# A minimum with a table in place of masks, and a second layer's attention in three parts

**Profiler page.** How to read it: one execution, slowest core, us unless ns; L and a number is a source line. 1 busy time by engine, 2 the same in 40 slices (tenths; PEclk the granted TensorE clock), 3 DMA queues, 4 the chain that set the end, 5 groups by cost and what they waited for, 6 DMA issues and landing times.

```text
span 220.1 us, 3664 instructions; the slowest of 8 cores (213.8 to 220.1 us)
## 1 busy us (share of the span) xinstructions
PE 207.2 (94%) x1356; PEld 133.9 (61%) x1356; DVE 141.0 (64%) x359; ACT 124.5 (57%) x192; POOL 42.6 (19%) x52
## 2 busy tenths in 40 slices
PE   8569999899999999999999999999999899899993
PEld 8446876575566666666666755665658876543332
DVE  0836786467677867866876776566546978686012
ACT  2013755458878878779679688683701250073750
POOL 7020201213224223322422332242200000000000
PEclk9955999999999999999999999999999999999999
DMA  4798074212207303307212023010000000000000
GB/s 114 125 334 325 7 279 165 82 19 81 95 8 271 105 3 95 96 4 262 87 36 95 15 83 97 0 51 1 0 0 3 0 0 0 3 0 0 0 4 24
DMA packets 7206, 16.35 MB, mean 74 GB/s; under 512 B 899, under 2 KB 1924, under 8 KB 6676
## 3 DMA queue, kind: packets, MB, share of 16 engines
q1 hardware_dynamic: 6724, 15.50, 21.0%
q10 hardware_dynamic: 464, 0.61, 1.7%
HBM read 15.94 MB, written 0.16 MB: 73 GB/s over the span
## 4 chain that ended last, share of the span: by engine, by line
PE 87%; DVE 7%; issue 3%; DMA 2%; DVEq 0%
PE ps L1051 21%; PE ps L1027 7%; PE ps L1029 7%; PE ps L1028 7%; PE ps L1279 3%; PE ps L1118 3%; PE ps L1315 3%; PE ps L1327 3%; DMA x_in<-in_x 2%; PE ps L1156 2%; PE ps L1046 2%; PE ps L1142 2%; PE ps L1281 2%; PE ps L1115 2%; PE ps L1138 2%
## 5 line engine op out<-in xcount | busy, mean ns | idle before, releaser
L463 ACT ACTIVATE hid_f<-ps,cols 128x512 f32<-128x512 f32 x64 | 42.2, 678 | 32.3 <-PE ps L1029 32.2
L1051 PE MATMUL ps<-hid_f,w_f 128*128 128x512 f32 x98 | 51.4, 609 | 0.6 <-issue 0.5
L1027 PE MATMUL ps<-xh_t,w_l 128*128 128x512 f32 x64 | 39.8, 622 | 0.0
L398 POOL TENSOR_TENSOR w_l<-w_f,w_h 128x512 fp32r<-128x512 f32 x16 | 20.4, 1277 | 70.2 <-ACT w_h L418 70.2
L452 ACT ACT_TABLE_LOAD x26 | 33.4, 1283 | 0.5
L411 POOL TENSOR_TENSOR acc<-acc,prod 128x512 f32<-128x512 f32 x14 | 17.8, 1268 | 46.4 <-DVE prod L669 46.4
L1029 PE MATMUL ps<-xl_t,w_h 128*128 128x512 f32 x64 | 25.5, 398 | 0.0
L1028 PE MATMUL ps<-xh_t,w_h 128*128 128x512 f32 x64 | 25.5, 398 | 0.0
L1051 PEld LDWEIGHTS ps<-hid_f,w_f 128*128 128x128 f32 x98 | 17.0, 188 | 5.6 <-issue 2.5
L682 DVE TENSOR_TENSOR w_l<-w_f,w_h 128x128 fp32r<-128x128 f32 x15 | 18.7, 1248 | 0.5
L911 DVE TENSOR_REDUCE mx<-ps 128x1 f32<-128x512 f32 (+1 forms) x24 | 15.6, 686 | 5.0 <-PE ps L1281 4.5
(11 more groups left out here) (234 smaller groups left out, 332.9 us busy)
## 6 DMA issues: line engine op xcount, KB each, us to landing
w_f<-in_w SPq DMA_DIRECT2D x32, 256.0 KB, 2.9
gate_b<-gates_scratch SPq DMA_DIRECT2D x4, 1024.0 KB, 6.7
cb<-in_c_b SPq DMA_DIRECT2D x1, 960.0 KB, 10.6
wts<-in_wts SPq DMA_DIRECT2D x1, 672.0 KB
turns<-in_c_rope SPq DMA_DIRECT2D x1, 512.0 KB, 10.9
x_in<-in_x SPq DMA_DIRECT2D x1, 256.0 KB, 4.6
wt_loc<-in_wt_loc ACTq DMA_DIRECT2D x1, 256.0 KB, 5.7
wt_cls<-in_wt_cls SPq DMA_DIRECT2D x1, 256.0 KB, 10.1
```

Source lines behind the costliest of these rows:

```text
L398: g.tensor_tensor(w1_l[:, e % 2, :], w1_f[:, e % WBUF, :], w1_h[:, e % 2, :].bitcast(F32), ALU.subtract).then_inc(w1_ready, 1)
L463: ins = nc.scalar.activation(hid_f[:, u % RING, :], bank(H_BANK + u % 2), ACT.Gelu, bias=b1[:, u:u + 1])
L1027: mm(dst, w1_l[:, s % 2, fs], xh_t[:, :], start=True, stop=False)
L1051: mm(bank(Y_BANK), w2_f[:, s % WBUF, f * P:(f + 1) * P], hid_f[:, u % RING, :], start=f == 0, stop=f == FC - 1).then_inc(chunk_done, 1)
```

**Starting point.**

| | before |
|---|---|
| time, median of 3 runs | 222.8 us (222.51 to 223.09) |
| the profiled execution | 221.93 us |
| its span on the slowest core | 220.1 us |
| TensorE matmuls busy | 207.2 us (94%) |
| VectorE busy | 141.0 us (64%) |
| ScalarE busy | 124.5 us (57%) |
| GpSimd busy | 42.6 us (19%) |
| chain that ended last | PE 87%, DVE 7%, issue 3%, DMA 2% |

**Computes.**

```python
# layer 0
xn = layernorm(x)
x = x + windowed_attention(xn) + experts_ffn(xn)   # 16 heads of 8, each position sees 16 neighbours to either side;
                                                   # 16 experts, all evaluated, 4 kept by a gate; exact gelu
# layer 1
xn = layernorm(x)
q, k = rope(xn @ wq), rope(xn @ wk)                # 16 query heads, 4 key heads
scores = where(causal, q @ k.T / sqrt(8), -inf)
x = x + softmax(scores) @ v @ wo + ternary_ffn(xn)
```

**Modification.** Three things are changed together.

1. First layer: the four matmuls that add the mask to the transposed scores are gone. After the exponential VectorE takes the minimum of the 128 x 768 probabilities with a table that holds 3e38 inside the window and 0 outside of it; TensorE's weighing waits for that.
2. Second layer: slot 0 is cut into two parts by key heads (0 and 1, then 2 and 3), each with its own maxima, its own shift and four pairs; slot 1 is the third part. The product of the ternary FFN goes to another PSUM bank, and eight buffers of probabilities stand in place of four. Filling matmuls ahead of the first pair are gone.
3. The four pairs of slot 1 are issued one after the other, their weighing behind them, and the ends of both slots alternate (sum 0, sum 1, context 0, context 1, final 0, final 1), each slot in a bank of its own.

```diff
+PARTS = ((0, 0, 2), (0, 2, 4), (1, 0, 4))
+NATS = [(n, g, kv, 4 // KEYS1[n]) for n, k0, k1 in PARTS for g in range(G) for kv in range(k0, k1, 4 // KEYS1[n])]
+PAIRS = ([(p, [(2 * p + a, j) for a in range(2)]) for p in range(2) for j in range(KEYS1[0])]
+         + [(2, [((2 * k + a) % GH, k // 2) for a in range(2)]) for k in range(2 * KEYS1[1])])
-PROBS = 4
+PROBS = 8
-SMALL = ["qkv", "shift 0", "shift 1", "sum 0", "context 0", "final 0", "sum 1", "context 1", "final 1"]
+SMALL = ["qkv", "shift 0", "shift 1", "shift 2", "sum 0", "sum 1", "context 0", "context 1", "final 0", "final 1"]
...
-        FFN_BANK = T_BANK + 3
+        FFN_BANK = PV1_BANK
+        END_BANK = (SMALL_BANK, T_BANK)
...
+            def clip(u):
+
+                n = queries(u // 2)
+                dve.wait_ge(exp_done, u + 1)
+                mine = prob[:, u % 2, 0:2 * GH * n].rearrange("p (b q) -> p b q", q=n)
+                v.tensor_tensor(mine, mine, keep_k[:, band(u // 2), 0:n].unsqueeze(1).broadcast_to([P, 2 * GH, n]), ALU.min
+                                ).then_inc(clipped, 1)
...
                     split_w2(s - 1)
+                if 0 <= u < UNITS0:
+                    clip(u)
+                if s:
                     for f in SPLIT_EARLY:
                         split_hidden(s - 1, f)
...
+            for p in range(len(PARTS)):
+                for u in NATS_OF[p][1 if p else 0:]:
+                    maxima(u)
+                shift_parts(p)
+                if p + 1 < len(PARTS):
+                    maxima(NATS_OF[p + 1][0])
+                small(f"shift {p}")
...
+            for what in SMALL[-6:]:
                 small(what)
...
-                for i in range(GH):
-                    mm(quad()[:, i, 0:2 * n].rearrange("p (a q) -> p a q", a=2), identb,
-                       band_k[:, band(tile), :].rearrange("p (h q) -> p h q", h=GH)[:, 0:2, 0:n], start=True, stop=False)
...
             def weigh(u):
                 tile, half = u // 2, u % 2
-                pe.wait_ge(exp_done, u + 1)
+                pe.wait_ge(clipped, u + 1)
...
-            for u in NATS_OF[0]:
+            for u in NATS_OF[0] + NATS_OF[1][0:2]:
                 scores1(u)
...
-            keep_busy(6, SMALL_BANK)
             small("shift 0")
-            pe.wait_ge(stack1_act, 4)
-            keep_busy(5, PV1_BANK)
...
+            for q in range(KEYS1[0]):
                 scores1_t(q)
+                for u in range(10 + 2 * q, 12 + 2 * q):
                     scores1(u)
...
+            small("shift 1")
+            for q in range(KEYS1[0], 2 * KEYS1[0] - 1):
+                scores1_t(q)
+                scores1(2 * q + 10)
+                if q > KEYS1[0]:
+                    weigh1(q - KEYS1[0] - 1)
+                    weigh1(q - 1)
+                scores1(2 * q + 11)
+            scores1_t(7)
+            weigh1(2)
+            weigh1(6)
+            small("shift 2")
+            weigh1(3)
+            weigh1(7)
+            scores1_t(8)
+            scores1_t(9)
+            scores1_t(10)
+            scores1_t(11)
+            weigh1(8)
+            weigh1(9)
+            weigh1(10)
+            weigh1(11)
+            for what in SMALL[-6:]:
                 small(what)
```

More of the change, by code:

```diff
@@ L68 @@
 KEYS1 = (4, 2)
[L69 to L72, removed]
+PARTS = ((0, 0, 2), (0, 2, 4), (1, 0, 4))
+NATS = [(n, g, kv, 4 // KEYS1[n]) for n, k0, k1 in PARTS for g in range(G) for kv in range(k0, k1, 4 // KEYS1[n])]
+NATS_OF = [[u for u, x in enumerate(NATS) if x[0] == n and k0 <= x[2] < k1] for n, k0, k1 in PARTS]
+PAIRS = ([(p, [(2 * p + a, j) for a in range(2)]) for p in range(2) for j in range(KEYS1[0])]
+         + [(2, [((2 * k + a) % GH, k // 2) for a in range(2)]) for k in range(2 * KEYS1[1])])
+FIRST_PAIR = [min(q for q, x in enumerate(PAIRS) if x[0] == p) for p in range(len(PARTS))]
 NP1 = len(PAIRS)
-PROBS = 4
-SMALL = ["qkv", "shift 0", "shift 1", "sum 0", "context 0", "final 0", "sum 1", "context 1", "final 1"]
-SMALL_AT = {4: ["shift 1"], 10: ["sum 0"], 11: ["context 0"]}
-FFN_FROM = 3
+PROBS = 8
+WEIGHED = [q for j in range(KEYS1[0]) for q in (j, KEYS1[0] + j)] + list(range(2 * KEYS1[0], NP1))
+SMALL = ["qkv", "shift 0", "shift 1", "shift 2", "sum 0", "sum 1", "context 0", "context 1", "final 0", "final 1"]
+FFN_FROM = 4
 def spans(*widths):
@@ L96 @@
                      ("pick_ident", SLOTS1 * P))
-CB16, N_CB16 = spans(("identb", P), ("band_q", 3 * GH * P), ("band_k", 3 * GH * QT),
+CB16, N_CB16 = spans(("identb", P), ("band_q", 3 * GH * P), ("keep_k", 3 * QT),
                      ("causal_q", SLOTS1 * 2 * P), ("causal_k", SLOTS1 * 2 * P))
@@ L119, in build @@
         band_q = cb16[:, CB16["band_q"]].rearrange("p (n c) -> p n c", n=3)
-        band_k = cb16[:, CB16["band_k"]].rearrange("p (n c) -> p n c", n=3)
+        keep_k = cb16[:, CB16["keep_k"]].rearrange("p (n c) -> p n c", n=3)
         causal_q = cb16[:, CB16["causal_q"]].rearrange("p (n c) -> p n c", n=SLOTS1)
@@ L191, in build @@
         rs = sb("rs", [P, H])
+        rs1 = sb("rs1", [P, SLOTS1, H])
         ctx_n = sb("ctx_n", [P, 2, P])
@@ L227, in build @@
         k1_st = k_st[:, :, 0:S]
-        nm1 = [nm[:, :, :, :].rearrange("p a b c -> p (a b) c"), sb("nm1", [P, G, P])[:, :, :]]
-        prob1 = [prob[:, 0, :], prob[:, 1, :]] + [w[:, 0:2, :].rearrange("p a f -> p (a f)") for w in (w2_f, w1_f)]
-        pvs = gate_b[:, 0, :]
+        nm1 = [sb("nm_a", [P, G, P])[:, :, :], sb("nm_b", [P, G, P])[:, :, :],
+               nm[:, :, :, :].rearrange("p a b c -> p (a b) c")]
+        q1_first = sb("q1_first", [P, S], F32R)
+        prob1 = ([prob[:, 0, :], prob[:, 1, :]] + [w[:, 0:2, :].rearrange("p a f -> p (a f)") for w in (w2_f, w1_f, prod)]
+                 + [sb(f"prob1_{n}", [P, 1024])[:, :] for n in range(3)])
+        pvs = [gate_b[:, 0, :], gate_b[:, 6, :]]
         outs = gate_b[:, 1, 0:SLOTS1 * D].rearrange("p (n d) -> p n d", n=SLOTS1)
@@ L255, in build @@
         (qk_full, v_full, v_ready, nat_ready, stackT_full, stack_act, stack_dve, s_full, nm_ready, shiftT_full, shift_ready,
-         t_full, exp_done, pv_full, norm_done, e_full, e_done, o_full, att_written, att_done, att_added, table_in) = sems(
+         t_full, exp_done, clipped, pv_full, norm_done, e_full, e_done, o_full, att_written, att_done, att_added, table_in) = sems(
             "qk_full v_full v_ready nat_ready stackT_full stack_act stack_dve s_full nm_ready shiftT_full shift_ready "
-            "t_full exp_done pv_full norm_done e_full e_done o_full att_written att_done att_added table_in")
+            "t_full exp_done clipped pv_full norm_done e_full e_done o_full att_written att_done att_added table_in")
         (yT_full, x2_ready, xn2_ready, x2T_full, x2T_done, xq_full, xq_ready, xh1_ready, xl1_ready, f_full, f_done, ffn_full, ffn_read,
@@ L293, in by_head, with shifted @@
             return t.rearrange("p (i c) -> p i c", c=RW)
+        def shifted(p):
+            return q1_first[:, :] if p == 0 else q1_st[:, PARTS[p][0], :]
         def queries(tile):
@@ L307, in t_pair @@
             return ps[:, a:a + 2, :]
-        N_ZEROED = 13
+        N_ZEROED = 14
         def split_count(s, f):
@@ L383, in _ @@
             g.memset(nm[:, :, :, :], 0.0).then_inc(zeroed, 1)
+            g.memset(nm1[0], 0.0).then_inc(zeroed, 1)
             g.memset(nm1[1], 0.0).then_inc(zeroed, 1)
@@ L549, in _ @@
             copy(q1_st[:, 1, :], ps[:, PV1_BANK, :]).then_inc(stack1_act, 1)
-            act.wait_ge(ffn_full, 1)
-            copy(ffn_s[:, :], bank(FFN_BANK)[:, 0:SLOTS1 * P]).then_inc(ffn_read, 1)
             def weighted(n):
[L555 to L559, removed]
+                act.wait_ge(pv1_full, (2 * KEYS1[0], NP1)[n])
+                copy(pvs[n], bank(PV1_OF[n])).then_inc(pvs_done, 1)
             for q in range(NP1):
@@ L563, in _ @@
                 if q >= PROBS:
-                    act.wait_ge(pv1_full, q - PROBS + 1)
+                    act.wait_ge(pv1_full, WEIGHED.index(q - PROBS) + 1)
                 nc.scalar.activation(prob1[q % PROBS], t_pair(q).rearrange("p a c -> p (a c)"), ACT.Exp, scale=SCALE
                                      ).then_inc(exp1_done, 1)
-                if q == FIRST_PAIR[1] + 1:
+                if q == 0:
+                    act.wait_ge(ffn_full, 1)
+                    copy(ffn_s[:, :], bank(FFN_BANK)[:, 0:SLOTS1 * P]).then_inc(ffn_read, 1)
+                if q == FIRST_PAIR[2] + 1:
                     weighted(0)
@@ L912, in maxima, with shift_parts @@
                                 ).then_inc(max1_done, 1)
[L914 to L917, removed]
+            def shift_parts(p):
+                n, k0, k1 = PARTS[p]
+                m = mx[:, n, :].rearrange("p (g k) -> p g k", g=G)[:, :, k0:k1]
+                dve.wait_ge(max1_done, NATS_OF[p][-1] + 1)
+                rows = nm1[p].rearrange("p g (i c) -> p g i c", c=RW)[:, :, k0:k1, :]
                 link(v.tensor_copy(rows[:, :, :, SHIFT_AT].bitcast(F32R), m))
@@ L926, in small @@
```

(71 more changed lines are left out.)

**Outcome.** New time over old: 0.9723, so faster.

The changed kernel takes 216.53 us (median of four runs, 216.07 to 217.62), the kernel before, beside it, 222.94 us. The ratio is 0.9723, with a 95% interval of 0.9696 to 0.9751: 2.8% faster.

What follows compares the result with a forecast made beforehand. The prediction took TensorE to bound the kernel, with 87% of the chain of waits; 222.8 - 2 (first layer) - 4 (second layer) = 216.8 us, with 214.0 to 219.8 us as the range.

Steps and rivals of the forecast that it cites:

- 2 us from the first layer: First layer's expert loop: dropping mask matmuls frees about 4 us of TensorE time, of which half, 2 us, is counted.
- 4 us from the second: Second layer: transposed scores start earlier, some work moves behind that start, and the net gain is 4 us.
- TensorE bounds the loop, and each unit frees at most 0.43 us of it: First layer's expert loop: TensorE is busy without a gap; ten full units of twelve, 12 x 0.35, about 4 us freed.
- The minimum would take 0.95 to 1.03 us and start when the exponential has ended.: First layer, VectorE: new 768-column work of 0.95 to 1.03 us after the exponential, ahead of the hidden split.
- VectorE would hand half of that gain back; 2 us counted.: First layer: normalising starts 0.1 to 0.3 us late, TensorE waits briefly at the shifts, 2 us of gain remain.
- The first transposed scores would start near 185.8 us in the time of the kernel before: Second layer: after eight maxima end at 183.66, shift parts, one maximum and the addition; start near 185.8 instead of 191.69.
- The last sums would come near 211, 4 us earlier than at 214.90; net gain 4 us.: Second layer: 23.2 us of TensorE work, plus six maxima's scores (2 to 3 us) and a third shift (0.6 us).
- The alternated ends would add a few tenths to the second slot's chain and take the first slot's out of the run.: Second layer's end: a few tenths of a us more in the second slot's chain; the first slot's leaves the run.
- The forecast's way to a slower end: Minimum delays weighing in all twelve slots and VectorE's order holds maxima back: 8 us lost, 226 us; slower 0.05.

**Why the forecast's total held though its two terms did not.**

The main cause of the measured outcome, 216.53 us in place of 222.94, is TensorE's work and its order, in two places. In the first layer the mask matmuls are gone from a loop that TensorE bounds, and the minimum in their place fills idle time of VectorE: the loop takes 120.74 us in place of 124.16, and with this part alone the kernel took 219.47 us against 222.22. In the second layer the transposed scores start 5.2 us earlier, and what is moved behind their start costs 2.7 us: the layer takes 49.3 us in place of 51.7, and with this part alone the kernel took 220.37 us. In the traces the two add up, 3.4 + 2.5 = 5.9 us; the median of the whole change is 6.4 us lower. (In the second layer each slot, a tile of 128 queries, goes through the same steps: row maxima of its score tiles, a shift that adds them to the queries, the transposed scores in pairs of banks, the weighing of the values, and at its end sum, context and final.)

The forecast was 2 us from the first layer and 4 us from the second. That the total, 6.0 us, came out was luck: the first was 1.4 us too low, the second 1.5 us too high, and the errors cancelled.

- **TensorE bounds the loop, and each unit frees at most 0.43 us of it** (forecast 0.35 us in each of twelve units, 4 us). It held, a little below that size: from the expert product ahead to the transposed scores it is 0.67 us before and 0.33 us after in the ten full units, 0.46 and 0.33 us in the two small ones, 3.7 us in all.
- **The minimum would take 0.95 to 1.03 us and start when the exponential has ended.** It took 0.94 us in a full unit. It started 0.3 us later than that, behind the subtraction of the weights, which GpSimd's sum held up (1.39 us in place of 0.29).
- **VectorE would hand half of that gain back; 2 us counted.** This step failed: of the 3.7 us freed the loop won 3.4. The forecast let normalising start 0.1 to 0.3 us late; its own numbers, 0.95 to 1.03 us of minimum in 1.25 - 0.35 = 0.90 us of idle time, give 0.05 to 0.13. In the trace normalising, which VectorE begins with a transpose of the weighing's result, starts 0.07 to 0.16 us behind the weighing in place of 0.07 to 0.09, and the idle time ahead of it went from 12.7 us over the twelve units to 0.2 us. How close that was, the minimum done twice in every unit shows: 230.74 us, the further 0.96 us of a unit paid in full and more.
- **The first transposed scores would start near 185.8 us in the time of the kernel before**, 17.4 us into the second layer. They start at 18.1 us there. The forecast let the shift's transposes follow the parts that VectorE makes for them at once; in TensorE's program a score tile of the second half and two matmuls of the FFN stand in front of them, 0.66 us, and VectorE waited 0.74 us for the transposes.
- **The last sums would come near 211, 4 us earlier than at 214.90; net gain 4 us.** This step failed in its size: the second slot's sum comes 2.5 us earlier, and the second layer won 2.5 us. Of the 1.4 us that are missing 0.7 is the later start. The other 0.7 lies between the first transposed scores and that sum: 25.9 us, where 185.8 to 211 leaves 25.2. But the forecast's own terms, 23.2 us, 2 to 3 us for six score tiles and 0.6 us for a third shift, add up to 25.8 to 26.8 us, to 211.6 to 212.6 and not to 211; only the first slot's ends, which it let leave the run without a size, could make up for that. They were worth 1.5 us: with the first slot's sum and context back in the run the kernel took 217.97 us, and that stretch 27.4 us. So had these ends stayed where they were, it would have grown by 4.2 us, from 23.2, where the terms allow 2.6 to 3.6. The six score tiles took 2.75 us, as forecast (by the starts of their matmuls 14 tiles take 6.27 us there, where 8 took 3.52). The shift was the term too small: the second one alone takes 1.38 us, as TensorE waits 0.78 us for VectorE's addition, and the third 0.59, where the one shift before took 0.39, as the scores behind it did not need it yet. Two products of the FFN, 0.3 us, came into the run as well and were put at nothing.
- **The alternated ends would add a few tenths to the second slot's chain and take the first slot's out of the run.** It held: behind the last weighing 6.1 us in place of 6.0, and 1.5 us less in the run than with slot 0's sum and context in it.

The early start was worth 3.0 us (starting only behind both halves' maxima gave 219.46 us in place of 216.53, and 52.3 us of second layer in place of 49.3), both slots' ends behind the run 1.5 us. Together that is more than 2.5 us, so what else was changed costs 2 us. It is seen with the late start: from the first transposed scores to the end of the last weighing the kernel still took 22.7 us, against 22.4 us before, although slot 0's sum and context had left that stretch. How these 2 us divide between the additional shift and the last four pairs, whose weighing waits for ScalarE, no run shows; this part is argued only. The other bank for the FFN and the eight buffers were not tried apart either.

The forecast's way to a slower end, 8 us lost against 4 won, would be 226.8 us and not 226; it did not come about.

**What to carry to other kernels.**

Work may be moved from the engine that is never idle to one that waits, up to the idle time that stands in the trace ahead of one operation in every round: count it there (1.0 to 1.3 us in the full units, less the new 0.94, less the 0.3 that the round gets shorter), not from the engine's share of busy time, which said 64% and would have let two minima pass. Where a maximum must be complete before anything else can start, cutting it into halves pays by the start that comes earlier (5.2 us here), but what is moved behind that start is paid again there (2.7 us). An additional shift costs the wait for its addition on VectorE, and not only its transposes, where the scores behind it need it at once (1.38 us here in place of 0.39). Short dependent ends of two independent results did best next to each other, behind the long run, where each fills the other's waits (1.5 us here).

**What the runs showed that I had not expected.**

An operation of VectorE with two operands in SBUF stood still while GpSimd did one that had started before it. When a second minimum pushed the 128x48 product under GpSimd's 1.30 us subtraction, it took 0.65 us in place of 0.21 and ended within 0.1 us of the subtraction's end. The weights' subtraction of 128x128 shows the same in nearly every round: 0.29 us at its shortest, 1.39 us in the median, since GpSimd's sum starts just ahead of it. And in one small unit of the changed kernel that subtraction came first and kept its 0.29 us, and the minimum of 128x256 behind it was held, 1.39 us in place of the 0.41 of the other small unit:

```profile
131.86 0.29 DVE L692 TENSOR_TENSOR w_l<-w_f,w_h 128x128 fp32r<-128x128 f32 x1
...
132.17 1.28 POOL L423 TENSOR_TENSOR acc<-acc,prod 128x512 f32<-128x512 f32 x1 [3.25 <-DVE prod L679]
...
132.34 1.39 DVE L800 TENSOR_TENSOR prob<-prob,cb 128x256 f32<-128x256 f32 x1 [0.19 <-ACT prob L507]
```

The Trainium skill's page "SBUF — State Buffer", section "SBUF: two separate sides", says that the port pair which VectorE and GpSimd share is an exclusive lock that whichever starts first holds for its whole instruction, also against VectorE operations with two SBUF inputs; the trace agrees with its 0.65 and 1.39 us. So delaying an operation of VectorE can cost more than the delay.
